# Moving the neighbour aggregation of a graph layer from the routing stage to the last stage

## The edit

The aggregation (matmul with `adjT`, maximum over 256 columns, bias and relu) leaves the first stage and stands in the last one. The tensor `xn_columns` in memory, its store and its load are gone; the last stage loads the normalised rows (`xn_rows`), TensorE transposes them as in the first stage, and ScalarE and VectorE split the result from PSUM. In the SyncE queue of the last stage the load for group n+2 (before: n+3) is issued in step n, ahead of the store of group n. ScalarE and VectorE do their work for the pair rows at the end of a step instead of its beginning.

```diff
 # first stage, SyncE
-                def store_T(i, q):
-                    sp.wait_ge(xT_done[q], C * (i + 1))
-                    sp.dma_start(xnT_dram[2 * i + q], xT[q].rearrange("p c t -> p (c t)"))\
-                        .then_inc(xT_stored[q], 16)
...
 # last stage, SyncE
+                def load_rows(i, q):
+                    row0 = (2 * i + q) * G * D
+                    wait_reuse(sp, x2T_done[q], i, C)
+                    wait_reuse(sp, gnn_done[q], i, G // 2)
+                    sp.dma_start(xn_rows[q], xn_dram[bass.ds(row0, G * D)].rearrange("(t d) n -> d t n", t=G))\
+                        .then_inc(xn_loaded[q], 16)
-                def load(i, q):
-                    wait_reuse(sp, x2T_hi[q], i, 1)
-                    wait_reuse(sp, x2T_lo[q], i, 1)
-                    sp.dma_start(x2T[q], xnT_dram[2 * i + q]).then_inc(x2_loaded[q], 16)
...
+                for q in range(2):
+                    sp.wait_ge(xn_stored[q], 16 * (NG // 2))
+                    load_rows(0, q)
                 load_residual(0, 0)
                 load_residual(0, 1)
-                load(1, 0)
                 def step(c):
                     i, q = c
-                    if not isinstance(i, int) or 2 * i + q + 3 < NG:
-                        load(i + 1 + q, 1 - q)
+                    if not isinstance(i, int) or i + 1 < NG // 2:
+                        load_rows(i + 1, q)
                     store(i, q)
                     if not isinstance(i, int) or i + 1 < NG // 2:
                         load_residual(i + 1, q)
...
 # first stage, VectorE
-                        for j in range(G // 2):
-                            dve.wait_ge(gnn_done[q], G // 2 * i + j + 1)
-                            dve.reduce_max(rec[q][:, K2 + 2 * j:K2 + 2 * j + 2],
-                                           psA[j][:].rearrange("p (t n) -> p t n", t=2), AX.X)\
-                                .then_inc(gmax_done[q], 1)
...
 # last stage, VectorE: xT_lo per half from PSUM; s_hid; then for group a
+                        for j in range(G // 2):
+                            dve.wait_ge(gnn_done[q], G // 2 * i + j + 1)
+                            dve.reduce_max(neigh_max[q][:, 2 * j:2 * j + 2],
+                                           psA[j][:].rearrange("p (t n) -> p t n", t=2), AX.X)\
+                                .then_inc(gmax_done[q], 1)
 # then h_lo and, for the group before,
+                        dve.tensor_scalar(neigh[q][:], neigh_max[q][:], bias[:, 0:1], 0.0, ALU.add, ALU.max)\
+                            .then_inc(neigh_done[q], 1)
 # then the pair rows, the residual and the output additions
...
 # first stage, TensorE
-                        def neighbours(j):
-                            pe.matmul(psA[j][:], adjT[:],
-                                      xn[q][:, 2 * j:2 * j + 2, :].rearrange("p t n -> p (t n)"),
-                                      start=True, stop=True).then_inc(gnn_done[q], 1)
...
 # last stage, TensorE
                 def step(a, bb, c):
+                    if a:
+                        i, q = a
+                        pe.wait_ge(xn_loaded[q], 16 * (i + 1))
+                        wait_before(pe, gmax_done, a, G // 2)
+                        for ch in range(C):
+                            for t in range(G):
+                                last = pe.transpose(psA[ch][:, t * P:(t + 1) * P], xn_rows[q][:, t, ch::C], ident[:])
+                            last.then_inc(x2T_done[q], 1)
                     if bb:
                         i, q = bb
-                        pe.wait_ge(x2T_hi[q], i + 1)
-                        pe.wait_ge(x2T_lo[q], i + 1)
+                        pe.wait_ge(x2T_hi[q], C * (i + 1))
+                        pe.wait_ge(x2T_lo[q], C * (i + 1))
 ...  (up pass of group bb, unchanged)
+                    if a:
+                        i, q = a
+                        pe.wait_ge(x2T_lo[q], C * (i + 1))
+                        for j in range(G // 2):
+                            pe.matmul(psA[j][:], adjT[:],
+                                      xn_rows[q][:, 2 * j:2 * j + 2, :].rearrange("p t n -> p (t n)"),
+                                      start=True, stop=True).then_inc(gnn_done[q], 1)
 ...  (down pass of group c, unchanged)
```

More of the change, by code:

```diff
@@ L36 @@
 G = 4
-REC = 7 * G
+REC = 6 * G
 def run_stages(engine, step, depth, pairs, peeled=1):
@@ L102, in build @@
     xn_dram = nc.dram_tensor("xn_rows", [B * D, N], F32, kind="Internal").ap()
-    xnT_dram = nc.dram_tensor("xn_columns", [NG, P, C * 512], F32, kind="Internal").ap()
     y_dram = nc.dram_tensor("slot_rows", [E * CAP, N], F32, kind="Internal").ap()
@@ L142, in build @@
         rec_all = sb("rec_all", [P, NG, REC], F32)
-        tok_all = sb("tok_all", [P, NG, 3, G], F32)
+        tok_all = sb("tok_all", [P, NG, 2, G], F32)
         slot_all = sb("slot_all", [P, NG, K2], U32)
@@ L176, in build @@
         idx8 = sb2("idx8", [P, G, 8], U32)
-        rec = sb2("rec", [P, K2 + G], F32)
+        rec = sb2("rec", [P, K2], F32)
         onehot = sb2("onehot", [P, G, TOPK, E], BF16)
@@ L197, in build @@
         xT_done = sem2("xT_done")
-        xT_stored = sem2("xT_stored")
         gate_done = sem2("gate_done")
         score_done = sem2("score_done")
-        gnn_done = sem2("gnn_done")
-        gmax_done = sem2("gmax_done")
         idx_done = sem2("idx_done")
@@ L222, in build @@
         table = work_a[0][:, 0:CAP // 2].bitcast(BF16)
-        psT, psA, psL, psP, psTab = bank[0:2], bank[3:5], bank[5], bank[6], bank[7]
+        psT, psW, psL, psP, psTab = bank[0:2], bank[3:5], bank[5], bank[6], bank[7]
         w13_raw = [work_a[q][:, 2048:2560].rearrange("p (w c h) -> p w c h", w=2, c=C) for q in range(2)]
@@ L273, in build @@
         pair_rows = [work_a[q][:, 0:K2 * N].rearrange("p (k n) -> p k n", k=K2) for q in range(2)]
-        x2T = [xn[q][:].rearrange("p t n -> p (t n)") for q in range(2)]
         slot_now = sb2("slot_now", [P, K2], U32)
-        tok_now = sb2("tok_now", [P, 3, G], F32)
+        tok_now = sb2("tok_now", [P, 2, G], F32)
+        xn_rows = [work_a[q][:, 2816:2816 + G * N].rearrange("p (t n) -> p t n", t=G) for q in range(2)]
+        neigh_max = sb2("neigh_max", [P, G], F32)
+        neigh = sb2("neigh", [P, G], F32)
         s_silu = [work_b[q][:, 0:1024].rearrange("p (s t) -> p s t", s=SH) for q in range(2)]
         s_hid = [work_b[q][:, 1024:2048].rearrange("p (s t) -> p s t", s=SH) for q in range(2)]
-        x2_loaded = sem2("x2_loaded")
+        x2T_done = sem2("x2T_done")
+        xn_loaded = sem2("xn_loaded")
+        gnn_done = sem2("gnn_done")
+        gmax_done = sem2("gmax_done")
+        neigh_done = sem2("neigh_done")
         slot_set = sem2("slot_set")
@@ L298, in build @@
         out_stored = sem2("out_stored")
-        psS, psY = [bank[2:4], bank[4:6]], bank[6:8]
+        psA, psS, psY = bank[0:2], [bank[2:4], bank[4:6]], bank[6:8]
         with nc.Block() as block:
@@ L316, in store, with step @@
                         .then_inc(xn_stored[q], 16)
-                def store_T(i, q):
-                    sp.wait_ge(xT_done[q], C * (i + 1))
-                    sp.dma_start(xnT_dram[2 * i + q], xT[q].rearrange("p c t -> p (c t)"))\
-                        .then_inc(xT_stored[q], 16)
[L323 to L331, removed]
+                def step(z):
+                    i, q = z
+                    if not isinstance(i, int) or i + 1 < NG // 2:
+                        sp.wait_ge(ln_done[q], G * (i + 1))
+                        load(i + 1, q)
+                    store(i, q)
                 load(0, 0)
@@ L341, in _ @@
                 sp.dma_start(sw2_raw, sw2.rearrange("(s p) n -> p s n", s=SH)).then_inc(sw_loaded, 16)
-                run_stages(sp, step, 2, NG // 2)
+                run_stages(sp, step, 1, NG // 2)
                 def load_up(i, q):
@@ L364, in store @@
                                  y_out[q][:].rearrange("p s n -> p (s n)")).then_inc(y_stored[q], 16)
[L366 to L371, removed]
                 def step(a, bb, c):
@@ L380, in step @@
                             load_down(i, 1)
-                    if bb and not a:
-                        first_loads()
                     if c:
                         store(*c)
+                def load_rows(i, q):
[4 more added lines that the diff above has]
+                        .then_inc(xn_loaded[q], 16)
                 load_up(0, 0)
@@ L529, in _ @@
                     pool.wait_ge(xn_stored[q], 16 * (NG // 2))
-                    pool.wait_ge(gnn_done[q], G // 2 * (NG // 2))
+                    pool.wait_ge(xnT_done[q], C * (NG // 2))
                 run_pairs(pool, step, E // 2)
@@ L551, in _ @@
                 act.wait_ge(s_wT, 2)
-                act.activation(adjT[:], psA[0][:, 0:P], ACT.Copy).then_inc(s_wTc, 1)
-                act.activation(gateT[:].rearrange("p c e -> p (c e)"), psA[1][:, 0:C * E], ACT.Copy)\
```

(78 more changed lines are left out.)

## What the kernel has to compute

```python
# x + gnn(layernorm(x)): W1 = W2 = adj, so C - A is just the bias b
A = jnp.einsum('od,bdn->bon', adj, layernorm(x))
out = jnp.max(relu(A[:, :, None, :] + b[None, :, None, None]), axis=-1)
# = relu(max_n A[b, o, n] + b[o]): one number per row
# the sum's other part, as the kernels split it:
xf = normalised rows                       # [16384, 256]
scores = sigmoid(xf @ gate_w.T); top 2 of 64, weights = 2.5 * s / sum(s)
routed = sum_k weight_k * expert_k(xf)     # expert: silu(x@w1) * (x@w3) @ w2
shared = (silu(xf @ sw1) * (xf @ sw3)) @ sw2
result = x + neighbour number + routed + shared
```

## Where the time went without the edit

| stretch | length | TensorE busy | VectorE busy | ScalarE busy | GpSimd busy | granted clock | DMA share |
|---|---|---|---|---|---|---|---|
| first stage, 100 to 150 us | 50 us | 43.83 | 50.00 | 38.23 | 41.24 | 1.00 | 0.57 |
| between stages, 275 to 280 us | 5 us | 0.00 | 3.09 | 0.00 | 3.90 | 0.50 | 0.27 |
| second stage, 350 to 400 us | 50 us | 49.16 | 37.37 | 34.20 | 38.42 | 1.00 | 0.85 |
| last stage, 850 to 900 us | 50 us | 39.47 | 36.43 | 22.88 | 39.03 | 0.97 | 0.78 |

### Its profile

How to read it: one execution, slowest core, us unless ns; L and a number is a source line. 1 busy time by engine, 2 the same in 40 slices (tenths; PEclk the granted TensorE clock), 3 DMA queues, 4 the chain that set the end, 5 groups by cost and what they waited for, 6 DMA issues and landing times.

```text
span 1011.1 us, 20062 instructions
## 1 busy us (share of the span) xinstructions
PE 869.5 (86%) x4809; PEld 700.2 (69%) x4809; DVE 772.6 (76%) x1837; ACT 608.4 (60%) x1734; POOL 744.3 (74%) x917
## 2 busy tenths in 40 slices
PE   6888888888579999989999999787887788878875
PEld 4555555555268888878888888676766677767764
DVE  5999999999747777767777767377677766776756
ACT  5877777877446666666666656254455445544533
POOL 4888878888577777677777674477777777777774
PEclk9999999999779999999999999999999999999888
DMA  6655566555258888888888877667787777777765
GB/s 198 233 189 187 200 206 216 187 187 202 64 152 268 270 272 266 259 256 265 272 269 268 262 243 234 234 195 243 226 236 240 229 220 242 240 242 238 236 199 164
DMA packets 139189, 227.71 MB, mean 225 GB/s; under 512 B 15584, under 2 KB 106144, under 8 KB 139168
## 3 DMA queue, kind: packets, MB, share of 16 engines
q1 hardware_dynamic: 114592, 160.33, 45.7%
q0 software_dynamic: 24576, 67.14, 25.0%
HBM read 143.52 MB, written 83.89 MB: 225 GB/s over the span
## 4 chain that ended last, share of the span: by engine, by line
POOL 29%; PE 22%; issue 17%; DMA 5%; DVE 2%; POOLq 0%; ACT 0%; DVEq 0%; SPq 0%; ACTq 0%
POOL work_a L539 24%; PE bank L267 16%; PE bank L978 5%; POOL xn L523 5%; DMA xn<-xn_rows,token_now 4%; DVE work_a L741 1%; DMA slot_rows<-x_in 1%; DMA xn<-xn_rows,token_of 1%; PE bank L940 0%; DVE rec L714 0%; DMA work_a<-slot_rows,slot_now 0%; DVE idx L734 0%; DVE work_a L853 0%; POOLq L67 0%; DVE top L721 0%
## 5 line engine op out<-in xcount | busy, mean ns | idle before, releaser
L539 POOL DMA_INDIRECT work_a<-slot_rows,slot_now x256 | 274.8, 1073 | 103.2 <-issue 82.2
L523 POOL DMA_INDIRECT xn<-xn_rows,token_now x248 | 253.0, 1020 | 84.8 <-issue 77.7
L267 PE MATMUL bank<-xT_hi,sw_hi 128*128 128x512 f32 x256 | 112.3, 439 | 66.9 <-DVE xT_lo L874 65.5
L674 ACT ACTIVATE work_a<-work_a,tok_now 128x256 f32<-128x256 f32 x128 | 66.6, 591 | 168.8 <-DMA work_a<-slot_rows,slot_now 168.8
L853 DVE SCALAR_TENSOR_TENSOR work_a<-work_a,tok_now 128x256 f32<-128x256 f32 x128 | 60.9, 488 | 103.0 <-ACT work_a L674 102.3
L267 PEld LDWEIGHTS bank<-xT_hi,sw_hi 128*128 128x128 f32 x256 | 52.8, 206 | 83.5 <-issue 72.6
L741 DVE TENSOR_SCALAR work_a<-slot_iota,rec 128x512 bf16<-128x512 f16 x256 | 107.7, 480 | 3.6 <-ACT pos_junk L573 3.6
L822 DVE TENSOR_TENSOR work_b<-work_b,bank 128x512 f32<-128x512 f32 x64 | 44.0, 688 | 84.8 <-PE bank L267 47.2
L267 PE MATMUL bank<-xT_hi,w_hi 128*128 128x512 f32 x256 | 108.2, 423 | 0.7 <-issue 0.5
L267 PE MATMUL bank<-xT_lo,sw_hi 128*128 128x512 f32 x256 | 108.2, 423 | 0.0
L267 PE MATMUL bank<-xT_hi,sw_lo 128*128 128x512 f32 x256 | 108.2, 422 | 0.0
(11 more groups left out here) (123 smaller groups left out, 2370.8 us busy)
## 6 DMA issues: line engine op xcount, KB each, us to landing
slot_rows<-x_in SPq DMA_DIRECT2D x64, 512.0 KB
work_a<-in_L_ffn_w_dram SPq DMA_DIRECT2D x192, 128.0 KB, 2.9
x_in<-in_x_dram SPq DMA_DIRECT2D x32, 512.0 KB, 3.8
xn_rows<-xn SPq DMA_DIRECT2D x32, 512.0 KB, 4.6
xn_columns<-work_b SPq DMA_DIRECT2D x32, 512.0 KB, 5.3
xn<-xn_columns SPq DMA_DIRECT2D x32, 512.0 KB, 5.6
res<-in_x_dram SPq DMA_DIRECT2D x32, 512.0 KB, 4.8
out_dram<-res SPq DMA_DIRECT2D x32, 512.0 KB, 3.4
```

The costliest lines, as they stand in the source:

```text
L267: last = pe.matmul(ps, wv, mv_, start=(n == 0), stop=(n == len(products) - 1))
L523: pool.indirect_dma_start(out=rows[q][:, s, :], out_offset=None, in_=xn_dram, in_offset=bass.IndirectOffsetOnAxis(ap=now[:, s:s + 1], axis ...
L539: pool.indirect_dma_start(out=pair_rows[q][:, k, :], out_offset=None, in_=y_dram, in_offset=bass.IndirectOffsetOnAxis(ap=slot_now[q][:, k: ...
L674: act.activation(pair_rows[q][:, TOPK * t, :], pair_rows[q][:, TOPK * t, :], ACT.Identity, bias=tok_now[q][:, 0, t:t + 1], scale=tok_now[q ...
```

## A guess before measuring

VectorE was taken to bound the first stage, gathers the last before the change, and a loop through the store and row load the last after it. 1013 - 30 + 425 (420 loop, 5 first steps) gave about 1408 us, range 1340 to 1480.

## Timing with the edit

Run time went up by 44.2%.

The changed kernel takes 1463.3 us (1460.57 to 1465.99, four runs) against 1013.46 us before: a ratio of 1.4422, 95% interval 1.4393 to 1.4452. The profiled execution took 1460.1 us by its span.

A forecast was written before the change was run, and what follows sets the result against it.

The forecast's parts named there:

- VectorE's tail: Last stage, behind the up pass: last s_hid, two maxima, h_lo, pair rows, residual and output, about 8.7 us a step.
- First stage, a gain of 30 us: First stage: VectorE loses two maxima, 1.26 us a group; GpSimd close behind leaves about 1 us for each of 32 groups.
- The removed store waited for by nobody: First stage: nobody on the VectorE path waits for the removed store, so its removal gives nothing more.
- The added work alone costs little: Last stage: transposes 1.2 and aggregation 2.2 us make TensorE's step 11.8 us, a little over the gathers' 11.0.
- The loop: Last stage: steps no longer overlap; the loop takes 24.7 us, 25.5 with clock and queues, plus 420 us over 29 groups.
- the allowance for quieter queues: Last stage: quieter queues may return 1.5 us of each step's loop.
- The low clock: Last stage: TensorE rests half of each step; the clock of 0.50 after a rest would add up to 4 us.
- The rivals: Follow-up forecasts' rival: added work on TensorE and VectorE, not the load's queue position, costs the time; no chance given.
- The way to the other side: Last stage: loads issued early enough, 11.0 to 11.8 us a group, first-stage gain stands, about 1000 us; faster given 0.04.

## Looking back

### Why the prediction was right: a loop through the output store

**The main cause.** In the changed kernel, SyncE's queue issues the load of rows for group n+2 behind the store of group n-1 and behind a residual load that waits for this store to land. TensorE begins step n+2 with transposes of just that load, and the output of group n-1 is only made in step n+1. So each step waits for the whole of the step before: 27.31 us read off one step (3.71 store, 0.96 issue, 5.90 load, 1.63 transposes, 6.77 up pass, 8.34 VectorE's tail), where gathers paced the steps at 11.0 us before. The last stage grew by 477.9 us, 470 of them in 29 steps of 27.2 instead of 11.0 us. With the same work and only the row loads issued two groups further ahead, the kernel took 996.11 us instead of 1463.3: the place of the load in the queue is worth 467 us, more than the whole loss.

**First stage, a gain of 30 us: right in size, not in what limits it.** The forecast was that VectorE, busy all the time, would lose its two maxima of 1.26 us per group, and that GpSimd would then stand close behind, leaving 1 us for each of 32 groups. The first gather of the second stage came at 244.56 us instead of 273.66, 29.1 us earlier. In the steady part a group took 6.79 us instead of 7.87, 1.08 less. GpSimd was busy 47.25 of 50 us, but VectorE stayed the busiest engine with 48.10, and its only wait was for ScalarE, 0.24 us in each group. So the maxima less this wait make up the gain, and no wait of VectorE for GpSimd shows.

**The removed store waited for by nobody: nothing in the runs speaks against it.** It was not tested apart. VectorE's maxima less its wait for ScalarE, 1.26 - 0.24 = 1.02 us, come close to the 1.08 us that a group gained.

**The added work alone costs little: right, and its size was over-counted.** The forecast counted 11.8 us of TensorE for a step, a little over the gathers. With the loads early enough TensorE's step is 10.92 us at full clock, busy 250.00 of 250 us, level with the gathers. The term that was mis-sized is the aggregation, 2.2 us counted from busy time, 1.31 us measured from the start of its first matmul to the start of the next pass. The records of matmuls that follow each other overlap: in the up pass each is 0.39 us long and they start 0.23 us apart, and the busy time of the aggregation is 1.88 us where its starts hold TensorE for 1.31. The distance of starts is what the step pays.

**The loop: right in its mechanism, 1.7 us a step too short.** 25.5 us was forecast and 27.2 measured; 29 steps of that make 49 of the 55 us by which 1463 lies above 1408. (For the first steps of the stage 5 us were allowed, and about 8 came.) The step that failed is the allowance for quieter queues, which was to return 1.5 us. The DMA share fell from 0.78 to 0.32 and nothing came back: the store's landing, the issue and the load took 3.71 + 0.96 + 5.90 = 10.57 us, where 9.3 were counted before the allowance. The load took 5.90 us against the 5 counted (a median of 5.6 stood on the page of before, and it stayed). It is issued 0.96 us behind the residual load, and the two are under way together; when it was issued right behind the store instead, it took 6.47 us. The other terms came out shorter and hid a part of the miss. VectorE's tail took 8.34 us, where about 8.7 were counted; the operations named for it add up to only 7.8 us by the means of the kernel before, so the count held 0.9 us more without saying for what.

**The low clock: right.** Up to 4 us a step were allowed for it, of which about 2.3 are in the 25.5 us. Stretches of 5 us of the kernel after (columns: busy us of TensorE, its weight loads, VectorE, ScalarE, GpSimd, then the granted clock, DMA share, GB/s):

```profile
915.00:920.00 5.00, 2.08 (x19) 1.88 (x17) 4.86 (x11) 1.53 (x4) 0.00 (x0) 1.00 0.00 0
920.00:925.00 5.00, 0.00 (x0) 0.00 (x0) 0.63 (x2) 0.00 (x0) 3.78 (x4) 0.69 0.61 180
925.00:930.00 5.00, 0.00 (x0) 0.00 (x0) 0.00 (x0) 0.00 (x0) 3.78 (x4) 0.50 0.92 276
930.00:935.00 5.00, 4.43 (x15) 3.85 (x16) 1.38 (x2) 1.19 (x2) 0.00 (x0) 0.50 0.20 68
935.00:940.00 5.00, 5.00 (x21) 3.94 (x20) 1.09 (x2) 1.72 (x3) 0.00 (x0) 0.94 0.00 0
```

While TensorE rests, its clock falls to 0.50, which is 1.2 GHz; it starts its step at 0.50 and is back near 1.00, 2.4 GHz, only after 935 us. Transposes and up pass take 8.40 us this way, against 916.36 - 909.90 = 6.46 us at full clock in the kernel with the early loads: 1.9 us in each step. The Trainium skill, "TensorE: Matmul & The Clock Gate", section "HAM oscillation — how this bites in real kernels", describes the same pattern: a loop whose matmuls wait for a DMA in every pass pays for the cold start again in every pass. This trace agrees, with 0.50 in the wait of each step.

**The rivals.** That the added work itself costs the time is refuted from both sides. Without the aggregation, a constant in its place, the kernel still took 1435.56 us. With all the added work but the loads further ahead it took 1062.87 us (one group) and 996.11 us (two groups). With the loads one group ahead, steps alternate between 10.99 and 16.08 us, 27.07 for a pair: the same loop, now closed over two steps. The store's landing is part of it, too. With the row load issued ahead of the residual load, so that it did not wait for the landing, the kernel took 1364.07 us, 99 less.

**Position and work together.** The kernel before, with only its load issued one group later, took 1132.44 us: a loop of 15.05 us. The rest of the loss comes from what now lies inside the loop. Between the landing of the load and the next store there were 6.58 us of work in that kernel, because TensorE's passes ran while ScalarE waited for the load. In the changed kernel they are 920.81 - 904.07 = 16.74 us, because TensorE waits for the load at the head of its step, and both passes and VectorE's tail come behind that wait. The load itself took 5.90 instead of 4.42 us. Which share of the 16.74 us comes from the transposes at the head and which from the pair rows' move to the end of VectorE's step was not separated.

**The way to the other side** was that the loads might be early enough after all, at about 1000 us. It did not happen in this kernel. Made to happen with two groups of distance, the time was 996.11 us.

### What to carry to other kernels

For every load in an in-order queue, write down what stands ahead of it, which step makes the thing that is waited for there, and which step needs the load; if the three close a loop, a step cannot be shorter than the sum around it divided by the steps that it spans, whatever the busiest engine does: here 27.2 us with one step, 13.4 in the mean with two, and no loop with the load two groups further ahead. Moving work into a later stage is cheap if that stage's engines have room, as here, where a step with the transposes and 1.31 us of aggregation in it took 10.92 us against 11.0 without them. The load for it must be issued as soon as its buffer is free, ahead of any store that waits for this step's output. The Trainium skill has the general form of this in "DMA: Bandwidth & Descriptors", section "Rules for kernel authors": issue the DMA early and wait late. The runs here put 467 us on it.

### What the runs showed that was not expected

- A load did not get quicker when the transfers about it halved: 512 KB of rows landed after 5.5 us in the median (700 to 1000 us) at a DMA share of 0.32, and after 5.9 in the kernel without the aggregation. The transposed copy of the same size landed after 4.4 us in the kernel before with the later load, at a DMA share of 0.52, and even its residual load beside it after 3.5 us instead of 4.7. The transposed copy moves 4 KB for each partition in one piece, the rows four pieces of 1 KB; whether this makes the difference was not tried.
- After the first stage lost 1.26 us of VectorE's work per group, ScalarE (44.87 of 50 us) and GpSimd (47.25) both came within 10% of VectorE: three engines were nearly level, so a further cut on VectorE alone should bring little there; this was not tried.
- Even with early loads the last stage took 10.6 us more than before (378.3 us from its first gather to the end, against 367.7), though its steps were no longer. The loss is at its start: the first store came 35.3 us after the first gather, against 22.4 before, as GpSimd rested 15.04 us after the gathers of the first two groups, until VectorE had added the first pair rows.
